# A two-layer graph network on one core: gather matmuls placed between scatter matmuls

**Trace summary.** One profiled execution on the slowest core, in us unless ns is written; L12 is line 12 of the kernel. 1 busy time (PEld: TensorE's weight loads), 2 busy tenths in 40 slices (PEclk: granted clock), 3 DMA queues, 4 the chain that ended last, 5 costly groups with the idle time before them and its releaser, 6 DMA issues.

```text
span 813.4 us, 21319 instructions
## 1 busy us (share of the span) xinstructions
PE 723.4 (89%) x5172; PEld 433.9 (53%) x5173; DVE 738.5 (91%) x1697; ACT 681.8 (84%) x1166; POOL 31.9 (4%) x55
## 2 busy tenths in 40 slices
PE   4599999999999999992529999999999999999984
PEld 4465555555555555551515565555655555565552
DVE  7999999999999999988719999999999999999995
ACT  4499999999999999970518998888988989889772
POOL 2410000000000000010300000000000000000010
PEclk9999999999999999996858999999999999999998
DMA  4666667767666666741834777667667777667757
GB/s 130 205 215 238 221 233 229 248 225 246 236 229 230 230 231 240 238 130 30 244 92 114 181 174 176 181 170 181 170 177 179 176 181 173 177 183 177 178 146 201
DMA packets 99133, 154.80 MB, mean 190 GB/s; under 512 B 21193, under 2 KB 87806, under 8 KB 99107
## 3 DMA queue, kind: packets, MB, share of 16 engines
q1 hardware_dynamic: 97026, 148.83, 62.9%
q0 software_dynamic: 1840, 5.63, 2.4%
q10 hardware_dynamic: 240, 0.04, 0.0%
HBM read 94.93 MB, written 48.64 MB: 177 GB/s over the span
## 4 chain that ended last, share of the span: by engine, by line
PE 23%; DVE 15%; DMA 7%; issue 5%; ACT 5%; SPq 3%; ACTq 1%; DVEq 0%
PE ps L1345 16%; DMA hoh<-one_hots_kept 6%; PE ps L1334 4%; DVE reg L1208 4%; DVE reg L1213 2%; DVE vst L1079 2%; DVE hoh L1073 2%; PE ps L1407 2%; ACT reg L783 2%; ACT habs L760 2%; DVE vst L1172 1%; DVE yq L1176 1%; SPq L609 1%; ACT hoh L770 1%; DVE msg L1216 1%
## 5 line engine op out<-in xcount | busy, mean ns | idle before, releaser
L1345 PE MATMUL ps<-hoh,vst 125*128 125x392 f16 x3300 | 579.5, 330 | 28.5 <-DVE vst L1079 21.4
L1345 PEld LDWEIGHTS ps<-hoh,vst 125*128 125x128 f16 x3300 | 309.6, 98 | 269.3 <-DVE vst L1079 44.5
L760 ACT ACTIVATE habs<-iota_hi,nodes 125x392 f32<-125x392 f16 x594 | 342.2, 628 | 2.6 <-DVE nodes L1061 2.3
L770 ACT ACTIVATE hoh<-habs 125x784 f16<-125x784 f32 (+1 forms) x330 | 261.5, 793 | 0.0
L1073 DVE TENSOR_SCALAR hoh<-iota_hi,nodes 125x392 f16<-125x392 f16 x726 | 194.7, 312 | 0.0
L1079 DVE TENSOR_TENSOR vst<-mpart,nodes 125x1280 f16<-125x1280 f16 x165 | 134.6, 816 | 0.0
L1079 DVE TENSOR_TENSOR vst<-gparts,nodes 125x1280 f16<-125x1280 f16 x165 | 134.3, 814 | 0.0
L1334 PE MATMUL ps<-ywin,est 59*128 x825 | 85.2, 224 | 22.9 <-issue 22.9
L1208 DVE TENSOR_TENSOR reg<-ps,reg 125x960 f32<-125x960 f32 x66 | 65.4, 990 | 33.5 <-ACT reg L783 32.4
L1334 PEld LDWEIGHTS ps<-ywin,est 59*128 59x128 f16 x825 | 62.9, 94 | 57.4 <-issue 44.3
L783 ACT COPY reg<-ps 125x960 f32<-125x960 f32 x66 | 53.3, 808 | 23.1 <-PE ps L1334 22.8
(11 more groups left out here) (181 smaller groups left out, 278.0 us busy)
## 6 DMA issues: line engine op xcount, KB each, us to landing
hoh<-one_hots_kept SPq DMA_DIRECT2D x170, 196.0 KB, 5.3
one_hots_kept<-hoh SPq DMA_DIRECT2D x165, 196.0 KB, 4.0
reg<-dst_scratch SPq DMA_DIRECT2D x35, 781.2 KB, 4.2
est<-eparts SPq DMA_DIRECT2D x108, 97.7 KB, 3.7
raw<-in_edge_dram SPq DMA_DIRECT2D x39, 195.3 KB, 6.0
nodes<-nodes_kept SPq DMA_DIRECT2D x35, 212.5 KB, 4.0
nodes_kept<-nodes SPq DMA_DIRECT2D x33, 212.5 KB, 4.5
efr<-in_edge_dram SPq DMA_DIRECT2D x35, 195.3 KB
```

What stands on the lines that cost most here:

```text
L760: ins = nc.scalar.activation(habs[:, c, a, :], iota_hi[:], ACT.Abs, bias=hi8[:, i, t:t + 1], scale=-1.0)
L770: nc.scalar.activation(hoh[:, k, first:first + m, :], habs[:, c, 0:m, :], ACT.Relu, bias=1.0, scale=-1.0).then_inc(z.hoh_act, 1)
L1345: ins = nc.tensor.matmul(acc, vst[:, k, a, g, :], hoh[:, k, a, :], start=False, stop=False, skip_group_check=True)
```

**Starting point.**

| What | Value |
|---|---|
| Time, median of 3 runs | 822.13 us (820.49 to 823.6) |
| Profiled execution, time and span | 815.37 us, 813.4 us |
| TensorE matmul, busy | 723.4 us (89%) |
| VectorE, busy | 738.5 us (91%) |
| ScalarE, busy | 681.8 us (84%) |
| Scatter matmuls, both layers (L1345) | 3,300, busy 579.5 us |
| Gather matmuls, first layer (L1316, 32 columns) | 825, busy 25.9 us |
| Gather matmuls, second layer (L1334, 128 columns) | 825, busy 85.2 us |
| 600 to 640 us: busy TensorE, VectorE, ScalarE | 39.52, 36.74, 35.61 us of 40 |
| 600 to 640 us: granted TensorE clock | 1.00 |

**Computes.**

```python
# layer 1
messages = einsum('eu,ev,uvw->ew', x[src], x[dst], W_tp)
out = zeros.at[src].add(messages)
x = layernorm(x + out @ weight.T + bias)
# layer 2
bond_mats = (edge_attr @ kernel + bias).reshape(E, 16, 16)
msgs = einsum('eij,ej->ei', bond_mats, x[dst])
x = layernorm(x + segment_sum(msgs, src, 3125))
```

**Patch.** In the second layer `edge_messages` becomes a generator that stops after each matmul. Its waits, its register loads and its first matmul come ahead of a chunk, and the other matmuls come one by one behind that chunk's scatter matmuls. The nine that are left of the second group of block n+1 stand in chunk 3 (k = 2). The first group of block n+2 starts ahead of chunk 4 (k = 3) and not of chunk 5; its matmuls stand behind four of each five scatter matmuls of chunks 4 and 5. The matmuls themselves, their number and what is gathered ahead of the first block are as before.

```diff
-                ins.then_inc(z.p_ready, 1)
-
-            def scatter(z, n, q, k):
+                    if t == tiles[-1]:
+                        ins.then_inc(z.p_ready, 1)
+                    yield
+
+            def all_of(messages):
+                for _ in messages:
+                    pass
+
+            def scatter(z, n, q, k, between=None, every=1):
...
                         ins = nc.tensor.matmul(acc, vst[:, k, a, g, :], hoh[:, k, a, :], start=False, stop=False,
                                                skip_group_check=True)
+
+                        if between and (a * 2 + g) % 5 < every:
+                            next(between, None)
                 ins.then_inc(z.scattered, 1)
...
             def step1(b, n, u, i, j, left):
                 q = n * NG
+                messages = None
                 for k in range(NK):
                     if k == 2 and left:
-                        edge_messages(b + 1, n + 1, (u + 1 if i == U - 1 else u), (i + 1) % U, q + NG + 1, 1)
-                    if k == 4 and left >= 2:
-                        edge_messages(b + 2, n + 2, (u + 1 if i else u), (i + 2) % U, q + 2 * NG, 0)
-                    scatter(L[1], n, n * NK + k, k)
+                        messages = edge_messages(b + 1, n + 1, (u + 1 if i == U - 1 else u), (i + 1) % U, q + NG + 1, 1)
+                        next(messages)
+                    if k == 3:
+                        messages = None
+                        if left >= 2:
+                            messages = edge_messages(b + 2, n + 2, (u + 1 if i else u), (i + 2) % U, q + 2 * NG, 0)
+                            next(messages)
+                    scatter(L[1], n, n * NK + k, k, messages, 5 if k == 2 else 4)
+                    if messages and k != 3:
+                        all_of(messages)
```

More of the change, by code:

```diff
@@ L1361, in first1 @@
                 for g in range(NG):
-                    edge_messages(0, r * NB, r * NJ, 0, q + g, g)
-                edge_messages(1, r * NB + 1, r * NJ, 1, q + NG, 0)
+                    all_of(edge_messages(0, r * NB, r * NJ, 0, q + g, g))
+                all_of(edge_messages(1, r * NB + 1, r * NJ, 1, q + NG, 0))
             def step1(b, n, u, i, j, left):
                 q = n * NG
+                messages = None
                 for k in range(NK):
                     if k == 2 and left:
-                        edge_messages(b + 1, n + 1, (u + 1 if i == U - 1 else u), (i + 1) % U, q + NG + 1, 1)
-                    if k == 4 and left >= 2:
-                        edge_messages(b + 2, n + 2, (u + 1 if i else u), (i + 2) % U, q + 2 * NG, 0)
-                    scatter(L[1], n, n * NK + k, k)
+                        messages = edge_messages(b + 1, n + 1, (u + 1 if i == U - 1 else u), (i + 1) % U, q + NG + 1, 1)
[8 more added lines that the diff above has]
+                        all_of(messages)
             def layer(z, first, step):
```

**Outcome.** New time over old: 1.1274, so slower.

The kernel took 926.38 us (median of 4 runs, 925.14 to 926.87) against 821.31 us before (819.85 to 823.6): the ratio is 1.1274, with a 95% interval of 1.1243 to 1.1305. That is 105 us slower, far outside the range of the prediction. The profiled execution of before took 815.37 us, less than any of its four timed runs, so the two profiles differ by 110 us and not by 105.

The account below looks back on a forecast made before the run. ScalarE and VectorE, waiting for each other, were taken to bound the kernel at 11.4 us a block; from 821.31 us only 1.4 us of gather waits and a microsecond or two of lag would go: 818.5 us, range 807 to 825.

Parts of the forecast that it names:

- a gather between scatters costs its columns: Second layer, TensorE: a 128-column gather should cost about 69 ns, on the line from first-layer gathers to scatter matmuls.
- The forecast relief of 1.15 us a block: Second layer: alternating removes about 1.15 us of TensorE's time per block, 37 us over 32 blocks, almost none gained at the end.
- What is left is issue work that hides: Second-layer gathers: some 46 ns of each one's 115 ns looks like issue work, hidden behind a scatter matmul when alternating.
- ScalarE and VectorE set a period of their own: Second layer: these engines wait almost only for each other, setting an 11.4 us period, so faster TensorE mostly waits for masked values.
- TensorE's slack would make up for the later gathers: Chunk 3: gathers of tiles 15 to 24 end about 1 us later; TensorE's slack should let it start that much earlier.
- The other side: Second layer: alternating costs each gather some 35 ns more, 0.9 us per block; TensorE limits at 850 us; slower, chance 0.14.

**Why the prediction was wrong.**

**The main cause.** The second layer's gather matmuls use 59 rows of TensorE and the scatter matmuls 125, and at each change between the two the next weights are not loaded while the current matmul runs. In the changed kernel a load is recorded at the start of its own matmul (both at 600.29 us), so alternating one by one shows a load twice per pair: a scatter and a gather took 0.43 us, where 0.173 us for a scatter and 0.058 us for a gather in a run make 0.23 us. Padding the gathers with zero rows to 128, with order and registers as in the changed kernel, moved each load to the start of the matmul ahead (635.04 us, for a gather at 635.21) and brought the pair to 0.23 us. With that padding the changed order took 848.45 us and the order of before 847.19 us; without it they took 926.38 and 821.31 us. That pins the 105 us to the row count. With the window at a constant offset, so that no register instruction stands ahead of a gather, the pair stayed at 0.43 us and the kernel at 927.35 us (one run); with the 59-row gathers in bunches of up to five it took 828.94 us.

A block of the second layer has 50 scatter matmuls and 25 gathers. Some 0.20 us for each gather is 5 us. Of these, 1.4 us replace the time that the gathers took beyond 58 ns each before, in their runs (115 ns on average); the rest, 3.6 us, is close to the 3.68 us by which a block grew (14.93 less 11.25 us). Over the second layer's blocks that is the 110 us by which its profile grew (524.39 less 413.95 us).

The Trainium skill, page TensorEngine Tiling (Array Packing), section Tiling Modes, says that changing the tiling mode drains the TensorE, and lists modes of 64 and of 128 rows. A price of about 0.10 us per change, on 59 rows beside 125 and not on 128 beside 125, would fit that; whether these matmuls run in two such modes, and whether the array itself is emptied or only the weight load is held back, no run here shows.

**The step that failed: a gather between scatters costs its columns.** The prediction drew a line from the first layer's gathers (31 ns for 32 columns) to the scatter matmul (173 ns for 392) and took 69 ns for a gather of 128 columns, with its weight load hidden. As a cost of columns this was near: in a run the first gathers start 56 to 66 ns apart. But the first layer's gathers have 128 rows, so neither point of that line held a change of row count. In the changed order a gather adds 0.26 us (0.43 less 0.173), almost four times the 69 ns. The forecast relief of 1.15 us a block became a load of 3.68 us.

**What is left is issue work that hides: right, but small beside the rest.** The prediction took the 46 ns of a gather beyond 69 ns for issue work that hides behind a scatter matmul. With the gathers padded to 128 rows, a gather between two scatters added 0.06 us, where later ones in a run start 120 to 170 ns apart. The same issue time had also hidden the two changes of rows per run: with the order of before, padding left a run of ten at the 1.43 us that it took with 59 rows, from the last scatter ahead of it to the first one behind.

**ScalarE and VectorE set a period of their own: confirmed as a limit from below.** The prediction read from their mutual waits that a faster TensorE would bring almost nothing. With padded rows and the changed order TensorE was busy for 161.89 of 180 us instead of 177.92, and a block took 11.40 us, against 11.25 before; ScalarE waited only 1.2 us of these 180 us for gathers, and 17.3 us for VectorE. So the change had almost nothing to gain even where its mechanism worked. In the changed kernel, at 14.93 us a block, TensorE was the limit, busy for 180.00 of 180 us, and ScalarE waited 102.3 us for gathers.

**TensorE's slack would make up for the later gathers: wrong here**, since there was no slack. The longest wait for a group of gathers was 2.8 us.

**The other side was named, and its size missed.** The prediction's strongest way to a slower kernel was just this, that alternating costs a gather more than in a run; it put 35 ns and 850 us on it. Against the 115 ns of a gather in the runs of before, the measured extra was some 145 ns (260 less 115), four times that. The 35 ns rested on no row of the second layer; one was there. In the trace of before the first gather of a run starts 0.27 us behind the last scatter (607.99 to 608.26 us), where a scatter follows a scatter after 0.173 us: half of the price of a pair, to be read before the change was made. A slower kernel had a chance of 0.14.

**What to carry to other kernels.**

Before matmuls of two kinds are interleaved, compare the rows that they use, and read from the trace what one change between them costs: the start of the first matmul of a run less the start of the last one of the other kind, against the spacing inside a run. Here 59 beside 125 rows cost about 0.10 us per change, which a run of ten or more pays twice and hides, and single matmuls pay each time; 128 beside 125 rows cost nothing that shows (a pair took 0.23 us). Where between 59 and 125 rows the price sets in, no run here shows. And ask what the freed time would buy: where two other engines wait only for each other, the answer is nothing.

**What else the runs showed of the hardware.**

In a run in which GpSimd wrote zeros during the first layer, for 25 us from 43.04 us on, it held VectorE: three one-hot instructions that take 0.77 us in the trace of before took 19.73 us, and the second layer began 23.4 us later than before. VectorE's timeline in that run (start us, us, work, count):

```profile
43.09 19.73 DVE L1078 TENSOR_SCALAR hoh<-iota_hi,nodes 125x392 f16<-125x392 f16 x3
62.74 0.80 DVE L1084 TENSOR_TENSOR vst<-gparts,nodes 125x1280 f16<-125x1280 f16 x1
63.48 5.36 DVE L1078 TENSOR_SCALAR hoh<-iota_hi,nodes 125x392 f16<-125x392 f16 x3
```

The Trainium skill, page SBUF — State Buffer, section Who interferes with whom, says that a VectorE instruction in a 2-port mode and a GpSimd instruction contend for a pair of ports, and that the one that comes second waits until the other has finished. The trace agrees: the one-hots wait, and the product with two inputs between them (0.80 us, 0.81 in before) does not. In which mode the one-hots ran, no run here shows. So an idle engine is not free to use: what it does can hold a busy one.
